# Perceiver block on one core: TensorE adds 12 instead of 8 of a step's 64 bias units

## The chip, the core and the metric

One core of a Trainium2 chip runs the whole program in one launch. The metric is device time in microseconds. Before the change the median of three runs is 2358.31 us (2353.14 to 2364.09).

The engines are called TensorE (PE in the rows; PEld is its weight load), VectorE (DVE), ScalarE (ACT), GpSimd (POOL) and SyncE (SP, which issues the transfers).

## The reference

Three residual blocks follow each other on x of shape (4, 128, 128). The first, a cross-attention over a context of 2048 rows in four layers, takes most of the time:

```python
for i in range(L):                       # L = 4 layers, N = 16 heads, H = 64, K = 32
    # _attention(_norm(x), src, dist, bias, ...):
    q = einsum('bfd,dnh->bfnh', x, Wq) * H ** (-0.5)
    k = einsum('btd,dnh->btnh', src, Wk);  v = einsum('btd,dnh->btnh', src, Wv)
    hbias = relu(dist[..., None] @ Wth + bth)          # 32 hidden values per (query row, context row)
    qs_bias = (hbias @ Wto + bto)[..., 0]              # one bias for all heads, (b, f, t)
    w = softmax(einsum('btnh,bfnh->bnft', k, q) + bias + qs_bias[:, None])
    x = x + einsum('bfnh,nhd->bfd', einsum('bnft,btnh->bfnh', w, v), Wo)
    x = x + relu(_norm(x) @ Wf1 + bf1) @ Wf2 + bf2
```

It is followed by a causal self-attention with 16 heads and a mixture of eight experts. `qs_bias` is what the change is about: for each of 128 x 2048 entries it is a sum of 32 terms `relu(dist * Wth[k] + bth[k]) * Wto[k]`, and it is different for each layer and each batch.

## The kernel before, in words

After a prologue (line 671) that merges weights, splits and transposes the context and builds the first bias, `cross_attention` (line 110) runs 16 steps, one for each pair of layer and batch. A step has 16 slots, one for each head (the last step, kind LAST, has 23, and the first is of kind FIRST). All queues are written out by hand, slot by slot, and each engine works through its own in order; semaphores tie them together.

In slot j of a step:

- TensorE (`body`, line 442) computes the scores of head j (`scores`, line 332: twelve fp16 matmuls, in two halves of 1024 columns, into `ps_s`). Then, in some slots, it adds one unit of the bias (`add_unit`, line 378). Then it mixes the values of an earlier pair of heads (`mix`, line 352: four pieces of six matmuls, into `ps_u`). In the middle of the mix stands one small product (`small_product`, line 412): projections in odd slots, queries of a later step in slots 0, 4, 8 and 12, a transposition in slots 2 and 6, the two products of the feed-forward network in slots 10 and 14.
- VectorE (`body`, line 592) takes the scores out of `ps_s` in two passes (line 615), adding the bias of this step and finding the extreme value; from that it makes the negated maximum (line 618). Then it adds units of the next step's bias (`add_unit`, line 555, instruction at line 568), with small work between the second and the third of a slot.
- ScalarE (`body`, line 486) makes units (`unit_of`, line 462): relu(side * Wth + bth) over 1024 columns. In the middle of a slot it computes the exponential of head j (line 499), which waits for the negated maximum.
- GpSimd (`parts_of`, line 260) splits the probabilities into an fp16 upper part (line 265) and a lower part (line 269), and SyncE transposes both by DMA (`turn`, line 213). `mix` in odd slots waits for the transposed parts of heads j-3 and j-2 and reads them from there on.

The bias of the next step is 64 units: two halves of 1024 columns by K = 32 terms. Unit m (0 to 63) has the term k = m % 32, and slot j has the units 4j to 4j + 3. The accumulator of a half is `ps_g` in PSUM, so its units form one chain: each adds onto what the one before left, and every unit waits for `bias_added` to count the one before it. On VectorE a unit is one instruction over 1024 columns, `unit * Wto[k] + ps_g` (the first of a half reads the mask in place of `ps_g`, the last writes the finished bias to SBUF). On TensorE it is two fp32 matmuls of 512 columns that accumulate into `ps_g`, with a diagonal matrix of `Wto[k]` as the weights. GpSimd builds these diagonals once a layer (line 305). `BY_TENSOR` (line 20) says which units TensorE takes: always the first of a slot. `unit` has four buffers, so ScalarE may be four units ahead of the additions.

The order around the change is that of line 445: scores of slot j, then the unit of slot j, then the mix. The unit waits for ScalarE's unit and for the last addition of slot j - 1 on VectorE; the second unit of the slot, on VectorE, waits for TensorE's.

Of the kernel before, what the change touches and what calls it, by code (L numbers as in the profile page):

```python
# [14 lines left out]
L, NH, HD = 4, 16, 64  # L15
# [1 line left out]
FILT = 512  # L17
NB = T // 128
UNITS = 2 * K
BY_TENSOR = tuple(4 * j for j in range(NH) if j % 2)  # L20
NDIAG = len(BY_TENSOR) // 2
FC = FILT // 128
STEPS = L * B
# [86 lines left out]
def cross_attention(nc, a, top, mem, sem, sbuf, psum, g_):  # L110
# [85 lines left out]
    def gw(s, col):  # L196

        lo = s // B * 4 * K + col
        return gw_all[:, lo:lo + 1]
# [59 lines left out]
    def _(pool):  # L259
# [32 lines left out]
        def body(kind, s, par):  # L292
            for j in range(NH):
# [7 lines left out]
                if j == 0 and kind != LAST and (kind == FIRST or (s + 1) % B == 0):  # L301
# [3 lines left out]
                    for n in range(NDIAG):  # L305
                        ins = pool.tensor_tensor(diag[:, n, :], ident[:, :],
                                                 gw(s + 1, 2 * K + BY_TENSOR[n]).to_broadcast([128, 128]), ALU.mult)
                    ins.then_inc(diag_ready, 1)
# [16 lines left out]
    def _(pe):  # L325
# [6 lines left out]
        def scores(kind, s, j):  # L332

            if j == 12:
                pe.wait_ge(small_out_v, small_count(kind, s, 0, "v"))
            elif j % 4 == 0 and kind != FIRST:

                pe.wait_ge(small_out_v, small_count(FIRST if s == 1 else MID, s - 1, j + 4, "v"))
            bcol = (s % B) * T
            for h in range(2):  # L340
                if not (kind == FIRST and j == 0):

                    pe.wait_ge(taken, at(s, 2 * NH, 2 * j - 1 + h))

                for q_part, c_part, c in ((0, 0, 0), (0, 1, 0), (0, 0, 1), (0, 1, 1), (1, 0, 0), (1, 0, 1)):
                    lo = (2 * h + c) * 512
                    mm = pe.matmul(ps_s[:, lo:lo + 512], q_t[:, q_part, j, :],  # L347
                                   ctx_t[:, c_part, bcol + lo:bcol + lo + 512],
                                   start=(q_part, c_part) == (0, 0), stop=q_part == 1)
                mm.then_inc(scored, 1)  # L350
# [27 lines left out]
        def add_unit(kind, s, m):  # L378

            half, k = m // K, m % K  # L380
            if half == 0 and k == BY_TENSOR[0]:
                pe.wait_ge(diag_ready, (s + 1) // B + 1)
            pe.wait_ge(unit_ready, at(s, UNITS, m + 1))
            pe.wait_ge(bias_added, at(s, UNITS, m))
            for lo in (0, 512):
                mm = pe.matmul(ps_g[:, lo:lo + 512], diag[:, BY_TENSOR.index(k), :], unit[:, m % 4, lo:lo + 512],  # L386
                               start=False, stop=True, skip_group_check=True)
            mm.then_inc(bias_added, 1)
# [53 lines left out]
        def body(kind, s, par):  # L442
            for j in slots(kind):
                if j < NH:
                    scores(kind, s, j)
                    if kind != LAST and 4 * j in BY_TENSOR:
                        add_unit(kind, s, 4 * j)
# [81 lines left out]
    def _(dve):  # L529
# [25 lines left out]
        def add_unit(kind, s, par, m):  # L555

            half, k = m // K, m % K
            if k in BY_TENSOR:
                return
# [877 lines left out]
```

## Time and profile before

| | |
|---|---|
| median of the runs | 2358.31 us (2353.14 to 2364.09) |
| the profiled execution's own time | 2356.86 us |
| its span | 2355.1 us |
| mean granted TensorE clock | 0.944 of full speed |
| busy: TensorE, its weight loads | 2006.6 us (85%), 1338.8 us (57%) |
| busy: VectorE, ScalarE, GpSimd | 2029.1 us (86%), 1910.3 us (81%), 1723.4 us (73%) |
| VectorE's bias additions onto `ps_g` (line 568) | 780, 1285 ns each |
| TensorE's unit matmuls (line 386) | 480 records, 696 ns each |
| VectorE's score passes (line 615) | 512, 1220 ns each |

The profile is that of one execution. Busy time is the time in which an engine has at least one instruction under way; consecutive matmuls overlap, and their ends are modelled. The idle time before an instruction is put down to what released it. The steps of the cross-attention lie between 146 and 2183 us of the span; each step but the last lasts 126 to 128 us.

### The profile page before, as it was taken

What the parts mean: (1) busy time and instruction counts of PE and PEld (TensorE: products, weight loads), DVE (VectorE), ACT (ScalarE), POOL (GpSimd) and SP (SyncE); (2) the same over time, 40 slices, a digit from 0 to 9 for tenths busy, and PEclk for the clock granted to TensorE, in tenths of its full rate; (3) what the DMA queues carried; (4) which work ended last, traced back from release to release, by engine and by line L of the source; (5) the groups of instructions that cost most, each with busy time, mean ns of one, the idle gap of its engine ahead of it and who ended that gap; (6) DMA issues with size and microseconds to landing.
All of it is one profiled execution on the core that took longest, in us unless ns stands there. A gap on an engine that the chain in (4) does not pass through costs nothing. (4 is left out here: it accounts for less than half of the span.)

```text
span 2355.1 us, 34587 instructions
## 1 busy us (share of the span) xinstructions
PE 2006.6 (85%) x12337; PEld 1338.8 (57%) x12337; DVE 2029.1 (86%) x3335; ACT 1910.3 (81%) x2201; POOL 1723.4 (73%) x725
## 2 busy tenths in 40 slices
PE   3768988898988888898889898889889888988779
PEld 3735555555655555565555555555555555655666
DVE  6989999999999999999999999999999999952442
ACT  5878989898989898898989898989889898833153
POOL 3337879787878888787978787888878797898100
PEclk8679999999999999999999999999999999998789
DMA  6648888878888888888888887888788877787300
GB/s 221 233 124 165 161 155 159 154 153 179 155 163 173 159 170 154 166 165 164 157 170 153 171 153 147 171 168 169 153 181 154 174 136 152 135 154 142 81 1 6
DMA packets 1100895, 359.04 MB, mean 152 GB/s; under 512 B 1075310, under 2 KB 1087284, under 8 KB 1092404
## 3 DMA queue, kind: packets, MB, share of 16 engines
q1 hardware_dynamic: 1096316, 356.61, 75.2%
q8 instruction: 99, 1.62, 0.3%
q10 hardware_dynamic: 4408, 0.22, 0.1%
q14 instruction: 72, 0.59, 0.1%
HBM read 75.47 MB, written 12.85 MB: 38 GB/s over the span
## 5 line engine op out<-in xcount | busy, mean ns | idle before, releaser
L469 ACT ACTIVATE unit<-side,gw_all 128x1024 f32<-128x1024 f32 x960 | 1139.2, 1234 | 11.3 <-DVE ps_g L568 2.9
L269 POOL TENSOR_TENSOR part<-probs,part 128x2048 f16<-128x2048 f32 x256 | 1046.5, 4088 | 20.5
L568 DVE SCALAR_TENSOR_TENSOR ps_g<-unit,gw_all,ps_g 128x1024 f32<-128x1024 f32 x780 | 1002.1, 1285 | 67.8 <-PE ps_g L386 18.2
L372 PE MATMUL ps_u<-probs_t,ctx_h 128*128 128x256 f16 x6144 | 778.0, 279 | 23.0 <-DMA probs_t<-part 23.0
L372 PEld LDWEIGHTS ps_u<-probs_t,ctx_h 128*128 128x128 f16 x6144 | 614.3, 100 | 220.0 <-issue 114.1
L265 POOL CAST part<-probs 128x2048 f16<-128x2048 f32 x256 | 483.9, 1890 | 331.0 <-ACT probs L499 330.9
L499 ACT ACTIVATE probs<-probs,negmax 128x2048 f32<-128x2048 f32 x256 | 512.4, 2002 | 259.2 <-DVE negmax L618 259.1
L347 PE MATMUL ps_s<-ctx_t,q_t 128*128 128x512 f16 x3072 | 706.2, 380 | 2.9 <-DVE tops L615 2.9
L615 DVE CUSTOM_DVE_ANT_0 probs<-ps_s,bias 128x1024 f32<-128x1024 f32 x512 | 608.5, 1220 | 16.0 <-PE ps_s L347 9.6
L347 PEld LDWEIGHTS ps_s<-ctx_t,q_t 128*128 128x128 f16 x3072 | 301.1, 98 | 314.4 <-DVE tops L615 3.9
L386 PE MATMUL ps_g<-unit,diag 128*128 128x512 f32 x480 | 272.3, 696 | 227.0 <-DVE ps_g L568 219.3
L386 PEld LDWEIGHTS ps_g<-unit,diag 128*128 128x128 f32 x480 | 88.4, 204 | 348.4 <-issue 228.6
L955 DVE SCALAR_TENSOR_TENSOR bias_sum<-first_unit,gw_all,bias_sum 128x2048 f32<-128x2048 f32 x30 | 89.8, 2995 | 3.6 <-ACT first_unit L923 2.7
L397 PE MATMUL ps_m<-w_value,mix_t 128*128 128x128 f32 x512 | 79.6, 279 | 0.6 <-ACT mix_t L524 0.6
L283 POOL TENSOR_TENSOR y_acc<-y_acc,y_part 128x256 f32<-128x256 f32 x80 | 79.1, 989 | 0.0
L923 ACT ACTIVATE first_unit<-side,gw_all 128x2048 f32<-128x2048 f32 x32 | 67.0, 2100 | 14.7 <-DVE bias_sum L955 14.7
L613 DVE MEMSET pace<- 128x1 f32 x512 | 30.2, 59 | 52.5 <-PE ps_s L347 43.5
L397 PEld LDWEIGHTS ps_m<-w_value,mix_t 128*128 128x128 f32 x512 | 69.0, 196 | 2.7 <-issue 0.8
L568 DVE SCALAR_TENSOR_TENSOR ps_g<-unit,gw_all,mask 128x1024 f32<-128x1024 f32 x30 | 70.4, 2345 | 0.2 <-issue 0.2
L408 PE MATMUL ps_m<-x_t,w_score 128*128 128x128 f32 x488 | 64.5, 275 | 0.0
L1080 POOL TENSOR_TENSOR rdev<-dev,half 128x4 f32<-128x4 f32 x3 | 3.1, 1018 | 82.8 <-DVE dev L1361 77.7
L618 DVE TENSOR_SCALAR negmax<-tops 128x1 f32<-128x1 f32 x256 | 54.7, 214 | 9.1
(196 smaller groups left out, 1319.7 us busy)
## 6 DMA issues: line engine op xcount, KB each, us to landing
side<-in_fside_BxSxS SPq DMA_DIRECT2D x16, 1024.0 KB, 6.8
mask<-in_mask_Bx1x1xS_ff SPq DMA_DIRECT2D x16, 1024.0 KB, 6.3
ctx_h<-ctx_parts SPq DMA_DIRECT2D x15, 1024.0 KB, 6.2
probs_t<-part SPq DMA_TRANSPOSE x512, 4.3
ctx_parts<-ctx_h SPq DMA_DIRECT2D x4, 1024.0 KB, 6.5
score_weights<-w_score SPq DMA_DIRECT2D x4, 1024.0 KB, 4.3
value_weights<-w_value SPq DMA_DIRECT2D x4, 1024.0 KB, 4.8
w<-in_L_ffn_w SPq DMA_DIRECT2D x16, 256.0 KB
```

Source lines behind the costliest of these rows:

```text
L265: pool.tensor_copy(part[:, j % 2, 0, :], probs[:, j % 2, :]).then_inc(upper_part, 1)
L269: pool.tensor_tensor(part[:, j % 2, 1, :], probs[:, j % 2, :], part[:, j % 2, 0, :], ALU.subtract).then_inc(lower_part, 1)
L283: pool.tensor_tensor(y_acc[:, :, :], y_acc[:, :, :], y_part[:, p % 2, :, :], ALU.add).then_inc(y_added, 1)
L347: mm = pe.matmul(ps_s[:, lo:lo + 512], q_t[:, q_part, j, :], ctx_t[:, c_part, bcol + lo:bcol + lo + 512], start=(q_part, c_part) == (0, 0) ...
L372: mm = pe.matmul(ps_u[:, 0:256], ctx_h[:, own, c_part, k, :], probs_t[:, par, p_part, k, :, :].rearrange("p h f -> p (h f)"), start=k == 0 ...
L386: mm = pe.matmul(ps_g[:, lo:lo + 512], diag[:, BY_TENSOR.index(k), :], unit[:, m % 4, lo:lo + 512], start=False, stop=True, skip_group_che ...
L397: mm = pe.matmul(ps_m[:, i * 128:(i + 1) * 128], mix_t[:, i * 128:(i + 1) * 128], w_value[:, (head + i) % NH, :], start=True, stop=True)
L469: act.activation(unit[:, m % 4, :], side[:, lo:lo + T // 2], ACT.Relu, scale=gw(to, k), bias=gw(to, K + k)).then_inc(unit_ready, 1)
L499: act.activation(probs[:, j % 2, :], probs[:, j % 2, :], ACT.Exp, scale=-1.0, bias=negmax[:, j % 2:j % 2 + 1], accum_out=sums[:, j:j + 1]) ...
L568: dve.scalar_tensor_tensor(out=bias[:, 1 - par, lo:hi] if k == K - 1 else ps_g[:, :], in0=unit[:, m % 4, :], scalar=gw(s + 1, 2 * K + k), ...
L615: dve.tensor_tensor_reduce(probs[:, j % 2, lo:hi], ps_s[:, lo:hi], bias[:, par, lo:hi], -1.0 / Q_UP, HIGH, ALU.add, ALU.min, tops[:, h:h + ...
L955: dve.scalar_tensor_tensor(out=bias[:, 0, :] if k == K - 1 else bias_sum[:, :], in0=first_unit[:, k % 2, :], scalar=gw_all[:, 2 * K + k:2 ...
```

## The change

One line decides which units TensorE takes:

```diff
--- before.py
+++ after.py
@@ -17,7 +17,7 @@
 FILT = 512
 NB = T // 128
 UNITS = 2 * K
-BY_TENSOR = tuple(4 * j for j in range(NH) if j % 2)
+BY_TENSOR = tuple(4 * j for j in range(NH) if j % 4)
 NDIAG = len(BY_TENSOR) // 2
 FC = FILT // 128
 STEPS = L * B
```

Before, TensorE takes the first unit of the odd slots (4, 12, 20, 28 of each half). After, it takes the first unit of all slots but 0, 4, 8 and 12 (4, 8, 12, 20, 24 and 28 of each half). `NDIAG` goes from 4 to 6: `diag` holds six matrices instead of four, and GpSimd builds six. VectorE leaves out the units in `BY_TENSOR` (line 558), so it now leaves out those of slots 2, 6, 10 and 14 as well. The place of the unit, behind the scores and ahead of the mix, is the same in the new slots.

## Rows read from the trace of the kernel before

**Rows 1.** Busy time by stretch, one steady step: us, busy (count), clock, DMA share, GB/s

```profile
1167.00:1294.30 127.30, 112.03 (x694) 72.34 (x693) 119.48 (x200) 113.99 (x125) 103.79 (x43) 0.97 0.83 166
```

**Rows 2.** Who waited for whom in that step: us in total, times, longest

```profile
PE ps_g L386 <- DVE ps_g L568: 13.4, 7, 2.6
ACT probs L499 <- DVE negmax L618: 12.7, 10, 2.2
```

**Rows 3.** Timeline of VectorE, slots 1 to 8: start, length, work, [idle before]

```profile
1174.58 1.22 DVE L615 CUSTOM_DVE_ANT_0 probs<-ps_s,bias 128x1024 f32<-128x1024 f32 x1
...
1177.12 1.28 DVE L568 SCALAR_TENSOR_TENSOR ps_g<-unit,gw_all,ps_g 128x1024 f32<-128x1024 f32 x1
...
1183.97 2.67 DVE L568 SCALAR_TENSOR_TENSOR ps_g<-unit,gw_all,ps_g 128x1024 f32<-128x1024 f32 x2
...
1189.42 1.22 DVE L615 CUSTOM_DVE_ANT_0 probs<-ps_s,bias 128x1024 f32<-128x1024 f32 x1
...
1193.32 1.29 DVE L568 SCALAR_TENSOR_TENSOR ps_g<-unit,gw_all,ps_g 128x1024 f32<-128x1024 f32 x1 [1.27 <-PE ps_g L386]
1195.01 0.35 DVE L584 SCALAR_TENSOR_TENSOR x_mid<-ps_m,rsum,x_mid 128x128 f32<-128x128 f32 x1 [0.40 <-PE ps_m L397]
...
1198.75 1.23 DVE L615 CUSTOM_DVE_ANT_0 probs<-ps_s,bias 128x1024 f32<-128x1024 f32 x1
...
1199.90 1.22 DVE L615 CUSTOM_DVE_ANT_0 probs<-ps_s,bias 128x1024 f32<-128x1024 f32 x1
...
1207.34 1.22 DVE L615 CUSTOM_DVE_ANT_0 probs<-ps_s,bias 128x1024 f32<-128x1024 f32 x1
...
1231.80 1.22 DVE L615 CUSTOM_DVE_ANT_0 probs<-ps_s,bias 128x1024 f32<-128x1024 f32 x1
...
1239.80 1.22 DVE L615 CUSTOM_DVE_ANT_0 probs<-ps_s,bias 128x1024 f32<-128x1024 f32 x1
```

**Rows 4.** Timeline of TensorE's matmuls, slots 1 to 3 of the same step

```profile
1174.13 1.96 PE L386 MATMUL ps_g<-unit,diag 128*128 128x512 f32 x4 [2.51 <-DVE ps_g L568]
1175.92 1.47 PE L372 MATMUL ps_u<-probs_t,ctx_h 128*128 128x256 f16 x12
1177.23 0.61 PE L397 MATMUL ps_m<-w_value,mix_t 128*128 128x128 f32 x4
1177.68 1.47 PE L372 MATMUL ps_u<-probs_t,ctx_h 128*128 128x256 f16 x12
1178.99 2.75 PE L347 MATMUL ps_s<-ctx_t,q_t 128*128 128x512 f16 x12
1181.58 1.47 PE L372 MATMUL ps_u<-probs_t,ctx_h 128*128 128x256 f16 x12
...
1189.57 3.64 PE L386 MATMUL ps_g<-unit,diag 128*128 128x512 f32 x4 [2.51 <-DVE ps_g L568]
```

**Rows 5.** Timeline of TensorE, slot 14: the second FFN product

```profile
1151.10 1.06 PE L439 MATMUL ps_m<-wf,hid_t 128*128 128x128 f32 x8
...
1152.51 1.48 PE L372 MATMUL ps_u<-probs_t,ctx_h 128*128 128x256 f16 x12
```

**Rows 6.** Busy time by stretch, the unit of slot 3 (the clock is 0.50)

```profile
1189.60:1193.00 3.40, 3.40 (x4) 1.26 (x5) 2.41 (x6) 2.29 (x3) 2.76 (x1) 0.50 0.79 148
```

**Rows 7.** The tile probs_t on SyncE, 1217.8 to 1218.6: head 5's lower part

```profile
L218 SPq DMA_TRANSPOSE probs_t<-part x1: 3647/3647/3647, 1218.3 to 1218.3; - x1
...
DMA to landing us min/median/max: 5.7/5.7/5.7
```

**Rows 8.** Timeline of VectorE in the step before: slots 9, 13, and next 0

```profile
1112.81 1.22 DVE L615 CUSTOM_DVE_ANT_0 probs<-ps_s,bias 128x1024 f32<-128x1024 f32 x1
...
1142.79 1.22 DVE L615 CUSTOM_DVE_ANT_0 probs<-ps_s,bias 128x1024 f32<-128x1024 f32 x1
...
1165.73 1.22 DVE L615 CUSTOM_DVE_ANT_0 probs<-ps_s,bias 128x1024 f32<-128x1024 f32 x1
```

**Rows 9.** The tile ps_g: durations in ns, min/median/max, of additions that read the mask

```profile
L568 DVE SCALAR_TENSOR_TENSOR ps_g<-unit,gw_all,mask x30: 1284/2679/2847, 148.6 to 1997.9; 128x1024 f32<-128x1024 f32 x30
```

## The prediction

> **What bounds the kernel now.** I read the busy shares by stretch first, then the waits of one steady step, then the timelines of VectorE and TensorE over that step, and last the landing of the transposed parts. A steady step (of the 15 that build a bias) takes 127.3 us, with VectorE busy 119.5, ScalarE 114.0, TensorE 112.0 and GpSimd 103.8 [rows 1]. TensorE's 112 is made of modelled, overlapping matmuls, so I use start-to-start distances instead. In the waits the reader sees one direction: TensorE waits 13.4 us for VectorE's bias additions, seven times of the eight in which it has to add a unit itself, and ScalarE's exponential waits 12.7 us for the negated maximum, ten times [rows 2]. VectorE seldom waits. So VectorE sets the step, and TensorE is tied to it at every unit that TensorE adds.
>
> VectorE's slot (one head) starts with the first score pass. In slot 1 the first addition comes 2.54 us behind it (1174.58 to 1177.12), and a chain of two additions takes 2.67, so one follows the other at 2.67 - 1.28 = 1.39 [rows 3]. TensorE, start to start: a unit 1.79 (1174.13 to 1175.92), half a mix 1.31, a projection of four fp32 matmuls 0.45, a slot's scores 2.59 [rows 4]. Eight fp32 matmuls are then 0.89, one 0.11. A slot without unit costs 2.62 + 2.59 + 0.11 to 0.89, so 5.3 to 6.1 (6.6 in slot 14, where the second FFN product takes 1.41 [rows 5]). Over 16 slots: 16 x 5.21 for mixes and scores, 8 x 0.45, 5 x 0.89, 2 x 0.11 and 1.41 make 93.0; eight units make it 107.4 of 127.3, twelve make it 114.5.
>
> **The change, part by part.** Removed: four VectorE additions a step (slots 2, 6, 10, 14), 4 x 1.39 = 5.6 us, 83 us in 15 steps. Added: four units on TensorE, 4 x 1.79 = 7.2 us a step. GpSimd builds six diagonals in place of four in four of the steps; it has 23 us of air a step [rows 1] and I cost that at nothing (without that cover, TensorE's first unit of a layer waits for two more products of 128 columns; at no more than the 1.28 of a 1024-column addition each, that is 4 x 2 x 1.28, 10 us at most). Nothing is added to a DMA queue.
>
> What matters is the order. TensorE's unit of slot j needs VectorE's last addition of slot j-1, and VectorE's first addition in slot j needs TensorE's unit. Now every unit slot follows a slot without one, so TensorE arrives early and stands about 2 us. After the change three unit slots follow each other, TensorE needing 7.1 to 8.4 us in each and VectorE 6.6 to 7.7. Slack that TensorE has in the first is used up in the second and third. I follow the four groups of slots, time zero at VectorE's start of the first slot; a unit's result reaches VectorE 1.96 + 0.11 = 2.07 after the unit's start (the 0.11 from 1189.57 + 3.64 to 1193.32), scores reach the second pass 2.75 + 0.04 after their start [rows 3, 4].
>
> Slots 1 to 4. The first unit starts at -0.45 as before, and the scores of slot 2 end at 7.00 (1181.58). The new unit runs 7.00 to 8.79 and its result is there at 9.07; VectorE made its own first addition of slot 2 at 9.39 (1183.97) and now needs the result there: free. Slot 3 began at 14.84 (1189.42) and now begins 1.39 earlier, at 13.45. TensorE's scores end at 14.11, unit until 15.90, result at 16.18 against a need at 15.99: 0.2 lost. The heads' sum behind it waits for the projection, which ends at 14.11 + 1.79 + 1.31 + 0.61 = 17.82, 0.5 late; from there to slot 4 are 3.74 (1195.01 to 1198.75). Slot 4 begins at 21.6; it began at 24.17 [rows 3]. Gain 2.6. More than 1.39, because the old slot 3 shows TensorE standing 2.51 us and then running its unit in 3.64 instead of 1.96 [rows 4] at a granted clock of 0.50, which is 1.2 of 2.4 GHz [rows 6]; after the change it does not stand there. In 12 of the 15 steps slot 3 lasts 9.2 us or more, in two 7.65 (gain there about 0.9), in the first 8.88. Mean gain 2.3.
>
> Slots 5 to 8. Same start: scores of slot 6 end at 7.0, new unit free, slot 7 starts at 13.6, its unit runs 14.11 to 15.90. Now the transposed lower part of head 5 is late: issued at 1218.3, landing after 5.7, which is 16.7 on this clock [rows 7] (16.6 to 17.1 in nine of ten steps that I measured, 18.5 in one). The mix starts at 16.8, 0.9 later than it could; scores of slot 8 from 19.87, second pass at 22.66, and 8.0 from there to slot 9 (1231.80 to 1239.80): 30.7 against 32.46 [rows 3]. Gain 1.8 here, where the old unit of slot 7 was partly slow; 1.0 in the seven steps where it was not. In five of the steps the unit of slot 5 ran at the lower clock; on the new path that costs about 1.5 there. Mean (8 x 1.8 + 7 x 1.0 - 5 x 1.5) / 15 = 0.9.
>
> Slots 9 to 12. TensorE: -0.45, then 1.79 + 5.66, 1.79 + 6.10, 1.79 + 3.07 to the scores of slot 12 at 19.75; second pass at 22.54, and 7.44 to the next slot's start (1199.90 to 1207.34): 29.98. It was 29.98 (1112.81 to 1142.79) [rows 3, 8]. Gain nothing: the 1.39 that VectorE sheds is spent waiting for scores.
>
> Slots 13 to 0. The second FFN product behind the new unit is ready at 7.0 + 1.79 + 1.31 + 1.47 + 0.04 = 11.6 where VectorE is at 10.7: 0.9 lost. Scores of slot 0 start at 20.27, second pass 23.06 against 22.94 before (1142.79 to 1165.73) [rows 3, 8]: minus 0.1. Against it, the two additions that read the mask, in slots 0 and 8, take 1.28 to 2.85 us [rows 9], longer where GpSimd's subtraction runs beside them; the subtraction follows slot 15's exponential and so ends earlier. I take 0.4 back. Mean 0.3.
>
> The Trainium skill, "SBUF — State Buffer", section "Who interferes with whom", says that a VectorE instruction with two SBUF inputs contends with a GpSimd instruction that reads SBUF. The spread of the mask additions agrees [rows 9]; by an exclusive lock the gain could be the whole 1.4 us in slot 0, which would take at most 15 us more off the time.
>
> Sum: 2.3 + 0.9 + 0 + 0.3 = 3.5 us a step, 52 in 15 steps. I take 6 off for other late landings in unit slots, which now stand on TensorE's path (0.4 a step; bounds 0 and 1.8, the latest of the ten landings less the usual one). 46 us off the profiled execution's own 2356.86 (span 2355.1 and 1.8 around it) gives 2310.9; the median of the runs shown is 1.45 above it, so 2312. The times below have these 1.45 in them too.
>
> **Bounds.** From below: all 83 us, and 15 for the mask additions, gone: 2260; I take 2274, since slots 9 to 12 have no room. From above: slots 1 to 4 keep only 0.9 and slots 5 to 8 nothing, with the rest as above: 1.2 - 0.4 = 0.8 a step, 2346; I take 2354, which has most of (b) below it.
>
> **Rivals.**
> (a) TensorE keeps up and the whole VectorE time falls out: 15 x 5.6 = 83, so 2275. For it: 107 of 127 us are used by TensorE now. Against it: the order above, three units in a row, and ScalarE's 114 of 121.7. The Trainium skill, "Trainium Kernel Development and Optimization", section "Performance Expectations", says to judge TensorE by the weight loads' busy share and not by matmul busy time. Those are 72.3 of 127.3 us here [rows 1], 57%, which speaks for much room and so for this rival; no row shows a matmul stream that leaves that room.
> (b) Nothing to be seen: late landings and a lower clock in slot 5 eat slots 1 to 8. 0.5 us a step, 2350. For it: three groups of four are at the balance of TensorE and VectorE within 1 us.
> (c) Slower, by the clock. TensorE still stands about 2 us ahead of slots 5 and 2.5 ahead of 1 and 9. If the first unit behind the stand in slots 5, 9 and 13 runs at half clock, each costs 3.64 - 1.96 = 1.68, and there it is on the path: 5.0 a step against 3.5 gained, a loss of 1.5 a step: 2381. It decides from two such units in slots 5 to 15 of each step on. Against it: in the steps before, the units of slots 9, 11 and 13 run at full clock.
>
> **How the numbers follow.** The forecast 0.62, (a) 0.12, (b) 0.17, (c) 0.09. The measurement tells a change from none at about 0.5%, 12 us, so from 2346.5 down it is faster: nearly all of the forecast, (a), and a fifth of (b), 0.74. Slower is (c), 0.09. The same 0.17. The range 2274 to 2354 leaves out about half of (a), a third of (b) and (c), 0.2 in all; the forecast's own is 2290 to 2335.
>
> **What would show it.** TensorE's matmul records of units number 720 instead of 480, VectorE's additions onto PSUM 720 instead of 780. Right: slot 3 near 8.1 us with its unit at full clock and no stand before it; stands ahead of units 1, 5, 9 and 13 only; VectorE waiting for scores at the start of slots 12 and 0, for units in 3, 11 and 15, and for the FFN product in slot 14; slots 9 to 12 unchanged in sum near 30.0. Wrong: slots 9 to 12 shorter by 1 us or more (then TensorE's chain is shorter than summed, rival a), or units at half clock in slots 9 to 15 (rival c), or mixes that wait for transposes in most unit slots (rival b).

## The result and the profile after

The changed kernel takes 2296.22 us (median of four runs, 2291.10 to 2297.48) against 2361.09 (2353.14 to 2364.09): a ratio of 0.973, 95% interval 0.9715 to 0.9745, or 65 us less. The forecast was 46 less. The profiled execution went from 2356.86 to 2291.10, its span to 2289.1; it is the shortest of the four, 5 us below their median.

Busy time over the whole span of the changed kernel, from its page:

```profile
PE 2060.2 (90%) x12577; PEld 1372.4 (60%) x12577; DVE 1941.1 (85%) x3275; ACT 1903.9 (83%) x2201; POOL 1731.6 (76%) x733
```

Three of its costliest groups (line, engine, operation, tiles, count | busy us, mean ns | idle before, and what ended most of it):

```profile
L568 DVE SCALAR_TENSOR_TENSOR ps_g<-unit,gw_all,ps_g 128x1024 f32<-128x1024 f32 x720 | 925.4, 1285 | 56.7 <-PE ps_g L386 12.3
...
L386 PE MATMUL ps_g<-unit,diag 128*128 128x512 f32 x720 | 351.8, 611 | 97.1 <-DVE ps_g L568 61.3
...
L613 DVE MEMSET pace<- 128x1 f32 x512 | 30.2, 59 | 70.5 <-PE ps_s L347 59.9
```

The change did what it says: 720 matmul records of units where there were 480, and 720 additions onto PSUM where there were 780. The mean record of a unit fell from 696 to 611 ns: fewer units ran at the lower clock. TensorE's idle time ahead of them fell from 227.0 to 97.1 us though there are half as many again. VectorE's wait for scores (the row of its memset) rose from 43.5 to 59.9: a small part of the waiting has gone over to VectorE.

A steady step by stretch, which answers to [rows 1], and then its waits, which answer to [rows 2]:

```profile
1005.30:1127.50 122.20, 115.42 (x711) 74.20 (x710) 113.72 (x196) 113.42 (x125) 106.91 (x49) 1.00 0.86 173
```

```profile
ACT probs L499 <- DVE negmax L618: 8.8, 9, 2.0
...
PE ps_g L386 <- DVE ps_g L568: 3.0, 2, 1.9
PE ps_g L386 <- ACT unit L469: 2.7, 2, 1.8
...
DVE pace L613 <- PE ps_s L347: 2.0, 3, 1.4
DVE x_all L645 <- PE ps_m L440: 1.0, 1, 1.0
PE ps_u L372 <- DMA probs_t<-part: 0.9, 1, 0.9
DVE ps_g L568 <- PE ps_g L386: 0.6, 2, 0.3
DVE x_mid L584 <- PE ps_m L397: 0.6, 1, 0.6
```

VectorE is busy 5.8 us less in the step, TensorE 3.4 more, and the step is 5.1 shorter. (This step is one of the better ones; the mean gain is 4.4, below.) TensorE waits for VectorE's additions twice and 3.0 us in place of seven times and 13.4. VectorE in turn waits for TensorE in four places (scores, the FFN product, units, the heads' sum), 4.2 us together, and TensorE's mix for a transpose. No engine is the one that all others wait for any more.

To see where the time went I measured, in each kernel, from VectorE's first score pass of slot 1 to that of slot 5, and so on round the step, mean over the 15 steps that build a bias. "Slow units" counts TensorE units that took more than 2.2 us from first to last record.

| kernel | slots 1 to 4 | 5 to 8 | 9 to 12 | 13 to 0 | slow units |
|---|---|---|---|---|---|
| before | 32.98 | 32.58 | 30.07 | 31.51 | 33 of 120 |
| after | 30.47 | 30.97 | 30.00 | 31.27 | 5 of 180 |
| gain | 2.51 | 1.61 | 0.07 | 0.24 | |
| forecast | 2.3 | 0.9 | 0 | 0.3 | (less 0.4 for landings) |

4.43 us a step are 66.5 us in 15 steps, which is the 65.8 that the profiled executions differ by.

### The profile page after: what moved, and what is told of

It is laid out like the page before. It is cut to its first block and busy times, and to the rows that moved or that the text cites. A ratio compares the mean times of both kernels' runs of the same rounds, so it can differ in the third digit from the quotient of the medians.

```text
span 2289.1 us, 35015 instructions
## 1 busy us (share of the span) xinstructions
PE 2060.2 (90%) x12577; PEld 1372.4 (60%) x12577; DVE 1941.1 (85%) x3275; ACT 1903.9 (83%) x2201; POOL 1731.6 (76%) x733
## 5 line engine op out<-in xcount | busy, mean ns | idle before, releaser
L568 DVE SCALAR_TENSOR_TENSOR ps_g<-unit,gw_all,ps_g 128x1024 f32<-128x1024 f32 x720 | 925.4, 1285 | 56.7 <-PE ps_g L386 12.3
L372 PE MATMUL ps_u<-probs_t,ctx_h 128*128 128x256 f16 x6144 | 761.3, 275 | 39.7 <-DMA probs_t<-part 39.6
L372 PEld LDWEIGHTS ps_u<-probs_t,ctx_h 128*128 128x128 f16 x6144 | 602.9, 99 | 236.5 <-issue 151.6
L386 PE MATMUL ps_g<-unit,diag 128*128 128x512 f32 x720 | 351.8, 611 | 97.1 <-DVE ps_g L568 61.3
L386 PEld LDWEIGHTS ps_g<-unit,diag 128*128 128x128 f32 x720 | 129.8, 191 | 239.7 <-issue 122.1
L613 DVE MEMSET pace<- 128x1 f32 x512 | 30.2, 59 | 70.5 <-PE ps_s L347 59.9
L283 POOL TENSOR_TENSOR y_acc<-y_acc,y_part 128x256 f32<-128x256 f32 x80 | 84.9, 1061 | 0.0
L524 ACT ACTIVATE mix_t<-ps_u 128x256 f32<-128x256 f32 x128 | 47.3, 370 | 16.9 <-PE ps_u L372 16.9
```

The lines of the kernel that those rows point to most:

```text
L283: pool.tensor_tensor(y_acc[:, :, :], y_acc[:, :, :], y_part[:, p % 2, :, :], ALU.add).then_inc(y_added, 1)
L372: mm = pe.matmul(ps_u[:, 0:256], ctx_h[:, own, c_part, k, :], probs_t[:, par, p_part, k, :, :].rearrange("p h f -> p (h f)"), start=k == 0 ...
L568: dve.scalar_tensor_tensor(out=bias[:, 1 - par, lo:hi] if k == K - 1 else ps_g[:, :], in0=unit[:, m % 4, :], scalar=gw(s + 1, 2 * K + k), ...
```

## The experiments

Theory 1 is the prediction's: a moved unit is worth what the order of its group of slots leaves of it, and part of the worth is that TensorE no longer stands, and so keeps its clock. Theory 2: every unit taken from VectorE is worth the same, whichever slot it is in. Each ratio below is against the kernel before on the same chip: 2361.84 us for slots 2 and 6, slots 10 and 14, the clock without the move, and the transposes of slot 7; 2360.22 us for the rest. Where a unit moves in one half of a step only, `DIAGS` names the terms whose diagonals GpSimd builds, and VectorE leaves units out by their number (`if m in BY_TENSOR`) instead of by their term.

**Slots 2 and 6 alone, slots 10 and 14 alone.**

```
-BY_TENSOR = tuple(4 * j for j in range(NH) if j % 4)
+BY_TENSOR = tuple(4 * j for j in range(NH) if j % 2 or j in (2, 6))    # the other: (10, 14)
+DIAGS = tuple(sorted({m % K for m in BY_TENSOR}))
```

> The kernel before with only the units of slots 2 and 6 added to TensorE's (ten a step). Theory 1 (the gain lies in slots 1 to 8: VectorE's time there and the slow unit that goes with TensorE's stand ahead of slot 3): slots 1 to 8 as in the changed kernel, 30.5 and 31.0 us mean against 33.0 and 32.6; slots 9 to 0 as before, 30.1 and 31.5; so nearly the whole gain, 2302 us. Theory 2 (each unit taken from VectorE gains the same, wherever it is): half the gain of 65, 2329 us.

> The kernel before with only the units of slots 10 and 14 added to TensorE's (ten a step). Theory 1: slots 9 to 12 stay at 30.0 and slots 13 to 0 at 31.3, 0.3 us a step, 2356 us. Theory 2: half the gain of 65, 2329 us.

Slots 2 and 6: 2308.07 us, ratio 0.9768 (0.9741 to 0.9794). Slots 10 and 14: 2350.62, ratio 0.9943 (0.9922 to 0.9964). The groups of slots of the first last 30.58, 31.16, 30.10 and 31.53, so its whole gain lies where its units are; nine of its 150 units are slow. Those of the second last 32.83, 32.80, 29.84 and 31.31, with 32 slow. The same 42 us of VectorE's work (30 additions of 1.39) brought 54 in one place and 11 in the other: theory 2 falls. Theory 1 had 2302 and 2356 us, so it put 6 us too much gain on the first and 5 too little on the second. The two halves add up to 2.9%, against 2.7% for the change.

**The clock without the move.** The kernel before, with nothing moved; the second half of the scores of slots 1, 3, 5 and 7 is computed twice, to the same values, so TensorE has 1.3 us of work where it stood.

```
+passes = ((0, 0, 0), (0, 1, 0), (0, 0, 1), (0, 1, 1), (1, 0, 0), (1, 0, 1))
+for q_part, c_part, c in passes * (2 if h == 1 and j in (1, 3, 5, 7) else 1):
```

> The kernel before, with the six matmuls of the second half of the scores done twice in slots 1, 3, 5 and 7 (1.30 us more of TensorE's work in each, where it stands 1.7 to 2.6; the second pass starts the sum anew, so the scores are the same). No addition is moved. Theory 1, its part on the clock (the slow units come from TensorE's stands ahead of them): units of slots 1, 3, 5 and 7 at full clock, slot 3 down from 9.33 to 7.65 in 13 steps, slot 7 with slot 8 down by 0.7 in 8, slots 1 and 5 by 1.3 and 0.8 in 5 each: about 37 us less, 2324 us, though nothing was taken off VectorE. Rival (the stands have nothing to do with the clock, or the clock's loss is not on the path): no change, 2361 us, or more if the scores come late.

2320.71 us, ratio 0.9821 (0.9797 to 0.9845): 41 us less, for more work and with every addition still on VectorE. TensorE's scores and units in slots 1 and 3 of one step, and then VectorE's score passes at the start of slot 3 and of slot 4:

```profile
1151.38 4.05 PE L348 MATMUL ps_s<-ctx_t,q_t 128*128 128x512 f16 x18
1156.63 1.95 PE L387 MATMUL ps_g<-unit,diag 128*128 128x512 f32 x4 [1.20 <-DVE ps_g L569]
...
1166.81 4.05 PE L348 MATMUL ps_s<-ctx_t,q_t 128*128 128x512 f16 x18
1172.07 1.95 PE L387 MATMUL ps_g<-unit,diag 128*128 128x512 f32 x4 [1.22 <-DVE ps_g L569]
```

```profile
1171.91 1.22 DVE L616 CUSTOM_DVE_ANT_0 probs<-ps_s,bias 128x1024 f32<-128x1024 f32 x1
...
1179.56 1.23 DVE L616 CUSTOM_DVE_ANT_0 probs<-ps_s,bias 128x1024 f32<-128x1024 f32 x1
```

The stand ahead of the units is 1.2 in place of 2.51, the unit of slot 3 takes 1.95 in place of the 3.64 of [rows 4], and slot 3 takes 7.65 in place of 9.33 [rows 3]. Slow units are 7 of 120. It is not all gain: in five steps the unit of slot 9, which had run at the full clock in every step, stood 2.1 to 2.3 and turned slow, and that group of slots went from 30.07 to 30.42.

**The changed kernel with its stands filled.** Slots 1 and 5 doubled as above, in slot 9 half as much.

```
+if h == 1 and j in (1, 5):
+    passes = passes * 2
+elif h == 1 and j == 9:
+    passes = ((0, 0, 0), (0, 1, 0), (1, 0, 0)) + passes
```

> The changed kernel with second-half scores done twice in slots 1 and 5 (1.30 us, where TensorE still stands 1.8 to 1.9) and half of that in slot 9. Theory 1: the units that still ran at the lower clock (4 or so of 15 steps, about 1 us each) do not any more and nothing else moves: 2291 us, with less spread; no unit of slots 1 to 9 over 2.2 us. Rival (the clock is no part of it, or these matmuls are late for VectorE): 2296 us or more.

2290.55 us, ratio 0.9702 (0.9677 to 0.9728), with one slow unit. The changed kernel had only five slow units to give back, at most some 8 us (5 x 1.68), and the interval overlaps its own (0.9715 to 0.9745), so these 6 us are not told apart from nothing. Read with the run before, this one gives an estimate of the split. With most of the clock loss out on both sides (7 and 1 slow units are left), the move is worth 2320.7 - 2290.6 = 30 us; filling the stands is worth 41 in the kernel before and 6 in the changed one. If the two add up, the 65 us are some 30 of moved work and some 35 of clock, and of the 83 us that VectorE sheds (60 x 1.39) only about 30 shorten the program by themselves.

**The transposes of slot 7.** In the changed kernel the mix of slot 7 waits for them. Here the load of the next context part (about 1 MB) is issued in slot 7 rather than in slot 5, where the transposes of head 5 run beside it.

```
-                if j == 5 and kind != LAST:
+                if j == 7 and kind != LAST:
```

> The changed kernel with the load of the next context parts issued in slot 7 instead of slot 5, so that it does not run beside the transposition of head 5's lower part, for which the mix of slot 7 waits about 1 us. Theory 1: that wait goes and VectorE starts slot 8 0.9 us earlier, but its addition that reads the mask then runs longer beside GpSimd's subtraction (ending 11 us after slot 7's start), which takes 0.6 to 0.9 back: 0 to 0.3 us a step, 2292 to 2296 us. Rival (the late landing counts in full): 0.9 us a step in 12 steps, 2285 us.

2296.96 us, ratio 0.9723 (0.9689 to 0.9757): as the changed kernel. VectorE in slots 7 and 8 of one step, first passes and the addition that reads the mask, and GpSimd's instruction beside it:

```profile
1312.87 1.22 DVE L615 CUSTOM_DVE_ANT_0 probs<-ps_s,bias 128x1024 f32<-128x1024 f32 x1
...
1320.01 1.23 DVE L615 CUSTOM_DVE_ANT_0 probs<-ps_s,bias 128x1024 f32<-128x1024 f32 x1
...
1322.58 2.57 DVE L568 SCALAR_TENSOR_TENSOR ps_g<-unit,gw_all,mask 128x1024 f32<-128x1024 f32 x1
...
1329.91 1.22 DVE L615 CUSTOM_DVE_ANT_0 probs<-ps_s,bias 128x1024 f32<-128x1024 f32 x1
```

```profile
1319.96 4.09 POOL L269 TENSOR_TENSOR part<-probs,part 128x2048 f16<-128x2048 f32 x1
```

The transposed lower part of head 5 now lands 4.2 to 5.1 us after its issue in all 15 steps, where it landed after 5.5 to 7.1 beside the load. The wait is gone and slot 7 lasts 7.14 where it lasted 8.25 (below). But VectorE reaches the mask addition of slot 8 while GpSimd has 1.5 us of its subtraction left, and the addition takes 2.57 in place of 1.44. Slot 8 lasts 9.90 in place of 8.77: 17.04 against 17.02 for both slots. In the mean of the 15 steps slot 7 falls from 8.20 to 7.17, slot 8 rises from 8.94 to 9.88, and both together go from 17.15 to 17.05: nearly all of the gain is given back one slot later. There is a further cost: the unit of slot 9 now stands 1.9 to 2.2 us (2.95 in the first step) where it stood 0.9 to 1.9. In the profiled execution, the longest of its four (2307.83), six of the 15 are slow, and slots 9 to 12 take 30.64 in place of 30.00.

**TensorE's chain in slots 9 to 12.** The changed kernel without the third product of the mix in those slots (the lower half of the context values is left out there). TensorE has 0.87 us less to do in each; nothing else changes.

```
+pairs = ((0, 0), (0, 1)) if 9 <= j <= 12 else ((0, 0), (0, 1), (1, 0))
+for c_part, p_part in pairs:
```

> The changed kernel with the third of the three products of each mix piece (lower part of the context) left out in slots 9 to 12, so its result is not the reference's: eight matmuls of 0.11 us less in each of these slots. Theory 1 (TensorE's chain of three units in a row is what bounds slots 9 to 12 now, at 29.88): these slots fall to the next limit, ScalarE's own work from one exponential to the next, 29.2, or VectorE's, 28.6: 0.7 to 1.3 us a step, 2277 to 2286 us. Theory 2 (VectorE's time alone, TensorE not on the path): no change, 2296 us.

2293.05 us, ratio 0.9709 (0.9687 to 0.9731). The group falls from 30.00 to 28.89, so TensorE's chain did set it. But the program is not told apart from the changed kernel, and theory 1's 2277 to 2286 us did not come: slots 13 to 0 rise by 0.72, and slots 5 to 8 by 0.9, where more units of slot 5 were slow (eight in place of three; 13 slow units in all). VectorE's wait for the FFN product in slot 14 and TensorE's two waits ahead of it:

```profile
1121.13 0.29 DVE L647 TENSOR_TENSOR x_all<-ps_m,x_mid 128x128 f32<-128x128 f32 x1 [1.26 <-PE ps_m L442]
```

```profile
1107.99 1.98 PE L388 MATMUL ps_g<-unit,diag 128*128 128x512 f32 x4 [1.24 <-ACT unit L471]
1110.94 1.47 PE L373 MATMUL ps_u<-probs_t,ctx_h 128*128 128x256 f16 x12 [0.97 <-DMA probs_t<-part]
```

From slot 10 on ScalarE runs without a pause in this step (its exponentials start at 1089.42, 1097.20, 1104.22, 1111.47 and 1118.49, with units and evictions end to end between them), and the unit of slot 13 waits 1.24 for it, where it waited 0.94 in the changed kernel. With one engine's chain shortened, ScalarE and the transposes are next; that is read from the waits of this step, and no run tests it.

**Slot 4 too.** Thirteen units; the forecast was 1.7 us a step from slots 1 to 8.

```
-BY_TENSOR = tuple(4 * j for j in range(NH) if j % 4)
+BY_TENSOR = tuple(4 * j for j in range(NH) if j % 4 or j == 4)
```

> The changed kernel with one more unit on TensorE, that of slot 4 (13 a step; the same term of the second half, slot 12, stays on VectorE). Theory 1 (what decides is the slack of TensorE's chain from one stand to the next): chain from unit 1 to the scores of slot 8 is 7 units and 8 slots, second pass of slot 8 at 51.7 us from slot 1's start, slot 9 at 59.7 against 61.4 now; the late transposed part of head 5 is in time then. 1.7 us a step, 2270 us. Rival (ScalarE, at 113 of 122 us, or the transposes bind first): 2290 us or more.

2277.58 us, ratio 0.9648 (0.9622 to 0.9674). Slots 1 to 4 take 28.99 and slots 5 to 8 take 31.69: 60.68 against 61.44, 0.76 and not 1.7. (By the medians, 2296.2 and 2277.6, the gain is 19 us or 1.2 a step.) Two mixes of slot 7 that wait for transposes, in two steps:

```profile
1055.21 1.47 PE L373 MATMUL ps_u<-probs_t,ctx_h 128*128 128x256 f16 x12 [1.29 <-DMA probs_t<-part]
...
1421.46 2.51 PE L373 MATMUL ps_u<-probs_t,ctx_h 128*128 128x256 f16 x12 [2.16 <-DMA probs_t<-part]
```

In the mean of the 15 steps the mix of slot 7 waits 0.90 us (0.05 to 2.16), as it did in the changed kernel (0.91). Theory 1 had the late part of head 5 in time here, so this wait is about what its 1.7 lacks (1.7 - 0.76 = 0.94).

**Slot 4 and filled stands.** The kernel above with the second half of the scores doubled in slot 1, and half as much added in slot 9.

```
+if h == 1 and j in (1,):
+    passes = passes * 2
+elif h == 1 and j == 9:
+    passes = ((0, 0, 0), (0, 1, 0), (1, 0, 0)) + passes
```

> The kernel with the unit of slot 4 as well (13 a step) and second-half scores done twice in slot 1, half of that in slot 9. Theory 1: as with slot 4 alone, less the last slow units in slots 1 and 9: 2267 us. Rival: no faster than slot 4 alone, or slower by the work added.

2275.40 us, ratio 0.9632 (0.9608 to 0.9656), one slow unit of 195: the shortest of all, 85 us below the kernel before, though not told apart from the one without the fill. Two forecasts on record have no measurement: that the unit of slot 12 in place of slot 4 would lose (2316 us by theory 1, 2278 by theory 2), and that the later context load would gain a little with thirteen units (2270).

## Why the prediction was right, and where its sizes were off

TensorE's units and first mixes with a wait in the changed kernel, a steady step from slot 1 on:

```profile
1011.89 1.95 PE L386 MATMUL ps_g<-unit,diag 128*128 128x512 f32 x4 [1.79 <-ACT unit L469]
...
1019.34 1.88 PE L386 MATMUL ps_g<-unit,diag 128*128 128x512 f32 x4
...
1026.37 1.88 PE L386 MATMUL ps_g<-unit,diag 128*128 128x512 f32 x4
...
1042.10 1.96 PE L386 MATMUL ps_g<-unit,diag 128*128 128x512 f32 x4 [1.93 <-DVE ps_g L568]
...
1059.68 1.47 PE L372 MATMUL ps_u<-probs_t,ctx_h 128*128 128x256 f16 x12 [0.95 <-DMA probs_t<-part]
...
1072.70 1.96 PE L386 MATMUL ps_g<-unit,diag 128*128 128x512 f32 x4 [1.10 <-DVE ps_g L568]
...
1102.58 1.95 PE L386 MATMUL ps_g<-unit,diag 128*128 128x512 f32 x4 [0.94 <-ACT unit L469]
```

VectorE in the same step: starts of slots 1, 3, 4, 5, 7, 9 and 13, and what it waits for:

```profile
1012.33 1.22 DVE L615 CUSTOM_DVE_ANT_0 probs<-ps_s,bias 128x1024 f32<-128x1024 f32 x1
...
1025.79 1.22 DVE L615 CUSTOM_DVE_ANT_0 probs<-ps_s,bias 128x1024 f32<-128x1024 f32 x1
...
1030.20 0.35 DVE L584 SCALAR_TENSOR_TENSOR x_mid<-ps_m,rsum,x_mid 128x128 f32<-128x128 f32 x1 [0.55 <-PE ps_m L397]
...
1033.94 1.22 DVE L615 CUSTOM_DVE_ANT_0 probs<-ps_s,bias 128x1024 f32<-128x1024 f32 x1
...
1042.54 1.22 DVE L615 CUSTOM_DVE_ANT_0 probs<-ps_s,bias 128x1024 f32<-128x1024 f32 x1
...
1056.12 1.22 DVE L615 CUSTOM_DVE_ANT_0 probs<-ps_s,bias 128x1024 f32<-128x1024 f32 x1
...
1064.37 1.22 DVE L615 CUSTOM_DVE_ANT_0 probs<-ps_s,bias 128x1024 f32<-128x1024 f32 x1
1065.54 1.22 DVE L615 CUSTOM_DVE_ANT_0 probs<-ps_s,bias 128x1024 f32<-128x1024 f32 x1
1066.93 1.44 DVE L568 SCALAR_TENSOR_TENSOR ps_g<-unit,gw_all,mask 128x1024 f32<-128x1024 f32 x1
...
1073.14 1.22 DVE L615 CUSTOM_DVE_ANT_0 probs<-ps_s,bias 128x1024 f32<-128x1024 f32 x1
...
1103.03 1.22 DVE L615 CUSTOM_DVE_ANT_0 probs<-ps_s,bias 128x1024 f32<-128x1024 f32 x1
...
1114.84 0.29 DVE L645 TENSOR_TENSOR x_all<-ps_m,x_mid 128x128 f32<-128x128 f32 x1 [1.01 <-PE ps_m L440]
```

*Slots 1 to 4, the mechanism.* Right to a tenth. Counted from VectorE's 1012.33, the unit of slot 2 starts at 7.01 (forecast 7.00), slot 3 at 13.46 (13.45), the unit of slot 3 at 14.04 (14.11) and at full clock, the heads' sum is 0.55 late (0.5), slot 4 starts at 21.61 (21.6). TensorE does not stand ahead of the units of slots 2 and 3, as said; against [rows 4] the stand of 2.51 and the 3.64 are gone.

*Slots 1 to 4, the mean.* 2.51 against 2.3. The step that I took as the pattern was not the worst: in six steps of before the unit of slot 1 was slow too, and in four of them the group lasted 34.0. Late landings in slot 3 (it lasts 9.3 to 9.5 in three steps) took about 0.4 of the mean back.

*Slots 5 to 8.* The mechanism is right: slot 7 starts 13.58 behind slot 5 (13.6), its mix waits 0.95 for the transpose (0.9), the second pass of slot 8 starts at 23.00 (22.66), slot 9 starts at 30.60 (30.7). That the last figure fits so well is luck: the scores came 0.34 late, and from the second pass to slot 9 took 7.60 in place of 8.0, since the mask addition of slot 8 took 1.44 where it had taken 1.84. In the mean that addition fell from 2.21 to 1.61, which I had put at nothing. The mean is the term that was mis-sized, and the largest miss of the sum: 1.61 against 0.9. I took off 1.5 for five slow units of slot 5 (six were slow before, by the same trace); three of the 15 are slow now and cost 1.1 each. The second step, where the units of slots 5 and 7 were both slow, had lasted 35.6 and alone gave 5.0 in place of 1.8. I also put seven steps at a gain of 1.0, though five of those had lasted 32.55 and had more to give. Nine of the 15 steps now last 30.6.

*Slots 9 to 12.* 29.89 from slot 9 to slot 13 (29.98), and 0.07 of mean gain against 0. The shortened mix showed the reason, TensorE's chain. *Slots 13 to 0.* VectorE waits 1.01 for the FFN product (0.9), 0.3 for the scores of slot 0 (0.1 lost), and the mask additions fall: over both slots the median is 2.13 us in place of the 2.68 of [rows 9], in slot 0 alone the mean goes from 2.48 to 2.08, the 0.4 that I took. 0.24 against 0.3.

```profile
L568 DVE SCALAR_TENSOR_TENSOR ps_g<-unit,gw_all,mask x30: 1284/2128/2244, 148.0 to 1930.7; 128x1024 f32<-128x1024 f32 x30
```

*The 0.4 for other late landings* came, and a little more: about 0.4 in slots 1 to 4 and 0.1 in slots 5 to 8. They lie inside the measured means of these two groups, while the forecast has them as a term of its own. Without them the groups gained 2.9 and 1.75 against 2.3 and 0.9. So the sum of 3.5 - 0.4 = 3.1 a step stood against 4.43: slots 5 to 8 were 0.85 too small, slots 1 to 4 were 0.6 too small, and the landings cost 0.15 more than forecast.

*The signs.* The waits of VectorE that were to show it in the same step, at the unit of slot 11, the scores of slot 12, the unit of slot 15 and the scores of slot 0:

```profile
1089.99 4.07 DVE L568 SCALAR_TENSOR_TENSOR ps_g<-unit,gw_all,ps_g 128x1024 f32<-128x1024 f32 x3 [0.30 <-PE ps_g L386]
...
1094.37 0.06 DVE L613 MEMSET pace<- 128x1 f32 x1 [0.31 <-PE ps_s L347]
...
1120.63 2.68 DVE L568 SCALAR_TENSOR_TENSOR ps_g<-unit,gw_all,ps_g 128x1024 f32<-128x1024 f32 x2 [0.29 <-PE ps_g L386]
...
1125.01 0.06 DVE L613 MEMSET pace<- 128x1 f32 x1 [0.32 <-PE ps_s L347]
```

For the unit of slot 3 the profile shows no wait. The six diagonals cost nothing that this step shows, as said: GpSimd builds them in it, and the unit of slot 1 stands 1.79 us, as in most steps in which none is built (1.79 or 1.80).

*The rivals.* (a) did not come: VectorE shed 83 us, and of the 65 that were gained about half are clock, by the estimate above. The Trainium skill, "Trainium Kernel Development and Optimization", section "Performance Expectations", would have TensorE's distance to its limit judged by its weight loads; they are 74.20 of 122.20 us here, 61%, and yet TensorE's chain set slots 9 to 12, so the measurement decides against reading room for this change from that share. (b) did not come: only slot 7 waits for transposes in most steps. (c) came too seldom to count: of the 45 units behind the stands of slots 5, 9 and 13 four were slow, three of slot 5 and one of slot 9 (its group lasted 31.55), and it decides only from two a step on.

## What to carry to other kernels

Work moved off the busiest engine is worth what the order of each stretch leaves of it: go through the stretches one by one, with start-to-start distances of the engine that takes it over, and expect the same move to be worth far more in one place than in the next (54 and 11 us here). Look in the trace for an engine whose granted clock falls behind its own stands: in this kernel 1.3 us of repeated matmuls in each of four stands brought 41 us, where moving the work brought 65. When a count of disturbed instances enters the sum, average the measured lengths of all of them, the longest too, instead of counting them against one pattern. And a term that stands by itself in the sum, as the late landings did, has to be looked for inside the measured groups.

## What the runs showed of the hardware

TensorE fell to the lower of its two clocks (granted 0.50, 1.2 of 2.4 GHz, [rows 6]) behind stands that lasted, from the second step on, 1.9 to 2.6 us, and 3.3 once. In the changed kernel one of the slow units of slot 5, behind a stand of 1.93, and the stretch that it lies in:

```profile
1164.13 3.36 PE L386 MATMUL ps_g<-unit,diag 128*128 128x512 f32 x4 [1.93 <-DVE ps_g L568]
```

```profile
1164.10:1167.40 3.30, 3.27 (x5) 1.24 (x6) 3.07 (x9) 2.08 (x3) 2.83 (x1) 0.57 0.85 160
```

In the step shown above the unit of slot 5 stands the same 1.93 and runs in 1.96, so the length of the stand alone does not decide. In the kernel before, the unit of slot 3 stood 2.51 in nine steps and was slow in eight of them, while that of slot 9 stood 2.3 to 2.5 in seven steps and was slow in none. With 1.3 us of matmuls more ahead of them, 59 of the 60 units of slots 1, 3, 5 and 7 ran at the full clock, behind stands of at most 1.4 from the second step on. What else decides stays open.

The price of a VectorE instruction that reads two SBUF operands beside GpSimd depends on how much of GpSimd's instruction is left: 1.44 and 2.57 us for the same addition, begun when 0.36 and 1.47 us of the subtraction were left. Over the kernel before, the changed one and that with the later context load, 77 of the 90 additions that read the mask began with 0.2 us or more of the subtraction left, and each of them ended 1.08 to 1.10 us behind the subtraction's end; with no instruction of GpSimd beside it the addition takes 1.28. The Trainium skill, "SBUF — State Buffer", section "Who interferes with whom", says that such a pair contends, and these two durations agree. GpSimd's instruction beside the shorter one, in the changed kernel:

```profile
1063.20 4.09 POOL L269 TENSOR_TENSOR part<-probs,part 128x2048 f16<-128x2048 f32 x1
```

It ends at 1067.29, 0.36 behind the 1066.93 at which the addition starts; the other is in the rows of the later context load (1319.96 + 4.09 against 1322.58).
